# Two pairs of the second stage's fronts, the KS loads and the zero fills moved into the first stage's block; first pair loaded first; spare matmuls ahead of three waits

## What was changed

- The first stage's loads: rows 0 and 1 of X and of C first, each with a semaphore; C moves to SyncE's queue and in two parts; three weights that only the output needs are counted apart. VectorE takes the moments of the first pair ahead of the rest. ScalarE runs one exp at the start.
- The tiles of the second stage's fronts are held by a class Front and the PSUM banks are shared, so that the fronts of pairs 0 and 1 can run in the first stage's block between its last rounds; those of pairs 2 and 3 stay in the second stage's block. The weights that the fronts derive are made in the first two rounds. The moments and 1/std of X are taken pair by pair.
- SyncE's program of the second stage (KS loads and zero fills) moves to the end of its program in the first stage's block.
- TensorE runs 5 spare matmuls (128x128, fp32) ahead of the scores, 10 ahead of the values and 10 ahead of the output projection of each pair.

The diff, cut to its core:

```diff
         @block.sync
         def _(sp):
-            sp.dma_start(X[:, 0:2, :], x[0:2].rearrange("b p t -> p b t")).then_inc(sx, 16)
-            sp.dma_start(X[:, 2:NB, :], x[2:NB].rearrange("b p t -> p b t")).then_inc(sx, 16)
+            sp.dma_start(X[:, 0:2, :], x[0:2].rearrange("b p t -> p b t")).then_inc(sx[0], 16)
+            sp.dma_start(C[:, 0:2, :], ctx_in[0:2].rearrange("b p t -> p b t")).then_inc(sw, 16)
+            sp.dma_start(X[:, 2:NB, :], x[2:NB].rearrange("b p t -> p b t")).then_inc(sx[1], 16)
+            sp.dma_start(C[:, 2:NB, :], ctx_in[2:NB].rearrange("b p t -> p b t")).then_inc(sc_, 16)
...
             sp.dma_start(route.bias[:, :], router_bias.partition_broadcast(P)).then_inc(route.s_w, 16)
+            sp.wait_ge(shared.s_kd, 16 * 8)
+            for j, part in enumerate(KPART):
+                sp.dma_start(shared.KS[16 * j:16 * (j + 1), :, :, :], shared.kd[:, part, :, :, :]).then_inc(shared.s_kin, 16)
+            sp.wait_ge(front.s_lp, 2)
+            sp.dma_start(shared.KS[96:99, :, :, :].rearrange("j b h t -> j b (h t)"), shared.one3[:, :].unsqueeze(1).broadcast_to([3, NB, 8 * T])).then_inc(shared.s_kin, 16)
+            sp.wait_ge(front.s_lp, 3)
+            per = N_TILES // 6
+            for j, rows in [(j, shared.XG[i]) for i in range(2) for j in range(3)] + [(2, shared.YD[0]), (2, shared.YD[1])]:
+                sp.dma_start(rows[P * per * j:P * per * (j + 1), :].rearrange("(p t) d -> p t d", p=P), shared.zeros[:, :].unsqueeze(1).broadcast_to([P, per, T])).then_inc(shared.s_zeroed, 16)
...
         @block.scalar
-            act.wait_ge(sw, 7 * 16)
+            act.wait_ge(s_id, 3)
+            nc.scalar.activation(warm[:, :], half[:, 0:1], ACT.Exp)
+            act.wait_ge(sw, 5 * 16)
...
+            for i in range(NP):
+                theta_phi(i)
                 if i >= 2:
                     relu(i - 2)
+                exps(i)
+                if i:
+                    take_pT(i - 1)
                     attended(i - 1)
+            normed(0)
+            take_pT(NP - 1)
+            previous(0)
+            relu(NP - 2)
+            attended(NP - 1)
+            silu(0)
+            normed(1)
+            take_projections(0)
+            previous(1)
+            take_projections(1)
+            relu(NP - 1)
+            silu(1)
+            take_projections(2)
+            take_projections(3)
...
         @block.vector
+                if i == 3:
+                    new_stats(0)
+                    moments_of_pair(0)
+            shift_of_pair(0)
+            layer_norm(NP - 2)
+            take_pT(NP - 1)
+            conv(0)
+            moments(NP - 1)
+            add_x(NP - 2)
+            new_stats(1)
+            moments_of_pair(1)
+            shift_of_pair(1)
+            layer_norm(NP - 1)
+            conv(1)
+            add_x(NP - 1)
+            new_stats(2)
+            moments_of_pair(2)
+            new_stats(3)
+            moments_of_pair(3)
...
         @block.tensor
+            def spare(bank, n):
+
+                for _ in range(n):
+                    nc.tensor.matmul(bank[:, 0:P], ident[:, :], ident[:, :], start=True, stop=True)
+
             def scores(i):
                 s = i % 2
-                pe.wait_ge(s_tps, i + 1)
                 if i:
                     pe.wait_ge(s_ex, i)
+                else:
+                    pe.wait_ge(s_id, 6)
+                spare(PS[2], 5)
+                pe.wait_ge(s_tps, i + 1)
...
+            def values(i):
+                s = i % 2
                 pe.wait_ge(s_gs, i + 1)
+                if i:
+                    pe.wait_ge(s_tv, i)
+                spare(PS[6], 10)
                 pe.wait_ge(s_pta, i + 1)
                 pe.wait_ge(s_ptd, i + 1)
...
             def project_out(i):
-                pe.wait_ge(s_h, i + 1)
+                if i == 0:
+                    pe.wait_ge(sw2, 3 * 16)
                 if i:
                     pe.wait_ge(s_xa, i)
+                spare(PS[7], 10)
+                pe.wait_ge(s_h, i + 1)
...
+            mean_over_rows(NP - 2)
+            attend(NP - 1)
+            turn(0)
+            values(NP - 1)
+            project_out(NP - 2)
+            project(0)
+            mean_over_rows(NP - 1)
+            turn(1)
+            project(1)
+            project_out(NP - 1)
+            project(2)
+            project(3)
 
 
 def stage_b(nc, shared):
...
-        @block.sync
-        def _(sp):
-            sp.wait_ge(shared.s_kd, 16 * 8)
-            for j, part in enumerate(KPART):
-                sp.dma_start(shared.KS[16 * j:16 * (j + 1), :, :, :], shared.kd[:, part, :, :, :]).then_inc(shared.s_kin, 16)
-            sp.wait_ge(s_one3, 1)
-            sp.dma_start(shared.KS[96:99, :, :, :].rearrange("j b h t -> j b (h t)"), one3[:, :].unsqueeze(1).broadcast_to([3, NB, 8 * T])).then_inc(shared.s_kin, 16)
-            sp.wait_ge(s_z, 1)
-            per = N_TILES // 6
-            for j, rows in [(j, shared.XG[i]) for i in range(2) for j in range(3)] + [(2, shared.YD[0]), (2, shared.YD[1])]:
-                sp.dma_start(rows[P * per * j:P * per * (j + 1), :].rearrange("(p t) d -> p t d", p=P), zeros[:, :].unsqueeze(1).broadcast_to([P, per, T])).then_inc(shared.s_zeroed, 16)
...
             dve.wait_ge(shared.s_btg, 16)
 
+            shift_of_pair(2)
+            shift_of_pair(3)
             absolute(0)
             rotate_q(0)
+            conv(2)
             choices(0)
+            conv(3)
             for i in range(4):
                 attend(i)
```

More of the change, by code:

```diff
@@ L111, in normed_rows @@
 def normed_rows(nc, r, dve, hh, X):
-    dve.wait_ge(r.s_rstd, hh + 4)
+    dve.wait_ge(r.s_rstd, hh + 8)
     for b in range(4 * hh, 4 * hh + 4):
@@ L201, in ranks, with __init__, moments_of_pair, shift_of_pair @@
     last.then_inc(r.s_rank, 1)
+class Front:
+    def __init__(f, sb, sem, shared):
+        L, H, DV = NB, 16, 16
+        f.rwd = sb("b_rwd", [P, H, DV])
+        f.wtmp = sb("b_wtmp", [P, 2, T])
+        f.wmean = sb("b_wmean", [P, 2, H])
+        f.lp1 = sb("b_lp1", [P, L, H])
+        f.mv = sb("b_mv", [P, L, 2])
+        f.vare = sb("b_vare", [P, L])
+        f.rstd = sb("b_rstd", [P, L])
+        f.shift = sb("b_shift", [P, L])
+        f.xn = sb("b_xn", [P, 2, 2, T])
+        f.XP = sb("b_XP", [P, 2, L + 1, P])
+        f.y = sb("b_y", [P, 2, 2, P])
+        f.xc = sb("b_xc", [P, 2, 2, 2, P])
+        f.Q = sb("b_Q", [P, L, P])
+        f.G = shared.WD0
+        f.D = sb("b_D", [P, L, H])
+        f.KV = shared.SHW[:, :].rearrange("p (l n) -> p l n", l=L)
+        f.s_lp, f.s_wd, f.s_shift = sem("b_consts"), sem("b_weights_ready"), sem("b_shift")
+        f.s_xn, f.s_t, f.s_xt, f.s_y, f.s_xc, f.s_p = (sem("b_" + n) for n in ("xn", "transposed", "prev_sb", "conv", "xc", "proj"))
+        f.s_qgd, f.s_kv = sem("b_qgd_sb"), sem("b_kv_sb")
+    def moments_of_pair(f, nc, link, stats, g):
+        for b in (2 * g, 2 * g + 1):
+            last = nc.vector.bn_aggr(f.mv[:, b, :], stats[:, b, :])
+        link(last)
+        return nc.vector.tensor_scalar(f.vare[:, 2 * g:2 * g + 2], f.mv[:, 2 * g:2 * g + 2, 1], EPS, None, ALU.add)
+    def shift_of_pair(f, nc, g):
+        ls = slice(2 * g, 2 * g + 2)
+        return nc.vector.scalar_tensor_tensor(f.shift[:, ls], f.mv[:, ls, 0], -1.0, f.rstd[:, ls], ALU.mult, ALU.mult)
+    def normed(f, nc, X, g):
+        for j in range(2):
+            l = 2 * g + j
+            last = nc.scalar.activation(f.xn[:, g % 2, j, :], X[:, l, :], ACT.Identity, bias=f.shift[:, l:l + 1], scale=f.rstd[:, l:l + 1])
+        return last
+    def turn(f, nc, banks, ident, g):
+        for c in range(2):
+            for j in range(2):
+                last = nc.tensor.transpose(banks[c][:, j * P:(j + 1) * P], f.xn[:, g % 2, j, c * P:(c + 1) * P], ident[:, :])
+        return last
+    def previous(f, nc, banks, cw, g):
+        for c in range(2):
+            last = nc.scalar.activation(f.XP[:, c, 1 + 2 * g:3 + 2 * g, :], banks[c][:, 0:256].rearrange("p (l b) -> p l b", l=2), ACT.Copy, scale=cw[:, c, 0:1])
+        return last
+    def conv(f, nc, banks, cw, g):
+        for c in range(2):
+            last = nc.vector.scalar_tensor_tensor(f.y[:, c, :, :], banks[c][:, 0:256].rearrange("p (l b) -> p l b", l=2), cw[:, c, 1:2],
+                                                  f.XP[:, c, 2 * g:2 * g + 2, :], ALU.mult, ALU.add)
+        return last
+    def project(f, nc, qg, kv, wa, wb, l):
+        g, j = l // 2, l % 2
+        for c in range(2):
+            nc.tensor.matmul(qg[:, 0:400], f.xc[:, g % 2, c, j, :], wa[:, c, :], start=(c == 0), stop=(c == 1))
+        for c in range(2):
+            last = nc.tensor.matmul(kv[:, 0:384], f.xc[:, g % 2, c, j, :], wb[:, c, :], start=(c == 0), stop=(c == 1))
+        return last
+    def take_projections(f, nc, qg, kv, l):
+        nc.scalar.activation(f.Q[:, l, :], qg[:, 0:P], ACT.Silu)
+        nc.scalar.activation(f.G[:, l, :], qg[:, P:P + T], ACT.Silu)
```

(247 more changed lines are left out.)

101 lines of the change are left out of this document (19 added, 82 removed).

## The program it belongs to

```python
x = x + _L0_xattn_ref(_layernorm(x, axis=-1), ctx_2048, ...)   # first stage
x = x + _L0_ffn_ref(_layernorm(x, axis=-1), ...)               # second stage
x = x + _L1_xattn_ref(_layernorm(x, axis=-1), ctx_2048, ctx_2048, L1_xattn_gamma)
x = x + _L1_ffn_ref(_layernorm(x, axis=-1), ...)

# first stage, per batch row:
scores = jnp.einsum('btl,bls->bts', theta_x, phi_x)
p = jax.nn.softmax(scores, axis=-1)
t_x = jnp.einsum('bts,bsl->blt', p, g_x)
h = relu((t_x - mu) * rsqrt(var + LN_EPS) * ln_gamma + ln_beta)
w_t = jnp.einsum('ol,blt->bot', out_w, h) + out_b[None, :, None]

# second stage:
x = silu(x_prev * conv_w[:, 0] + x * conv_w[:, 1])
q = silu(x @ Wq); k = x @ Wk; v = x @ Wv; g = x @ Wg
qk = tril(einsum('bhld,bhmd->bhlm', q_exp, k_exp)) * HDK ** (-0.5)
o = jnp.einsum('bhlm,bhmd->bhld', qk, v)
out = (silu(g) * headnorm(o)) @ Wout
```

## Where the time went without the edit

| What | Value |
|---|---|
| Time, median of 3 runs | 456.88 us (455.91 to 457.99) |
| The profiled execution's own time | 452.61 us |
| Its span | 451.0 us |
| Mean granted TensorE clock | 0.835 of full |
| Busy: TensorE, VectorE, ScalarE, GpSimd | 306.3, 260.2, 131.4, 125.0 us |
| Granted clock in 42 to 54, 54 to 66, 66 to 78, 78 to 90 us | 0.78, 0.50, 0.64, 0.50 |
| X, first two rows: from issue to landing | 2.9 us |
| C, all rows in one load: from issue to landing | 11.3 us |
| k_parts stores: from issue to landing | 4.6 us (median of 8) |
| Zero fills, 2,048 KB each: from issue to landing | 16.7 us (expert_rows_in, median of 6), 17.4 us (expert_rows_out, median of 2) |

### Its profile

One profiled execution on the slowest core, in us unless ns is written; L12 is line 12 of the kernel. 1 busy time (PEld: TensorE's weight loads), 2 busy tenths in 40 slices (PEclk: granted clock), 3 DMA queues, 4 the chain that ended last, 5 costly groups with the idle time before them and its releaser, 6 DMA issues. The chain is left out here.

```text
span 451.0 us, 6346 instructions
## 1 busy us (share of the span) xinstructions
PE 306.3 (68%) x2204; PEld 198.7 (44%) x2204; DVE 260.2 (58%) x579; ACT 131.4 (29%) x269; POOL 125.0 (28%) x169
## 2 busy tenths in 40 slices
PE   0665654199628760262589979698498998959882
PEld 0343332155316650110345546346376776746352
DVE  3265544516999957862368886568426643447144
ACT  0153310556320110010356656220026443414110
POOL 1724223403300006000001020047770003730472
PEclk9987856589788986555589999889879999998997
DMA  8201700898999900699143400295699994994333
GB/s 260 90 0 14 136 1 0 105 128 170 384 353 339 300 0 2 125 162 121 15 144 143 144 4 3 78 416 218 211 413 349 363 307 139 318 356 152 129 103 98
DMA packets 59717, 76.62 MB, mean 170 GB/s; under 512 B 5227, under 2 KB 55147, under 8 KB 57859
## 3 DMA queue, kind: packets, MB, share of 16 engines
q1 hardware_dynamic: 43171, 53.27, 40.1%
q10 hardware_dynamic: 13120, 13.47, 12.1%
q0 software_dynamic: 3392, 9.44, 6.3%
HBM read 41.37 MB, written 34.70 MB: 169 GB/s over the span
## 5 line engine op out<-in xcount | busy, mean ns | idle before, releaser
L1206 DVE TENSOR_REDUCE c_nm<-pm 128x2 f32<-128x512 f32 x64 | 41.0, 684 | 29.2 <-PE pm L1274 28.6
L1171 ACT ACTIVATE c_pT<-c_pe 128x1024 f32<-128x1024 f32 x32 | 32.7, 1024 | 40.1 <-PE c_pe L1293 40.1
L1524 POOL DMA_INDIRECT expert_rows_in<-XN,d_slots x32 | 31.9, 996 | 15.8 <-issue 15.8
L1293 PE MATMUL c_pe<-c_QS,KS 99*128 99x256 bf16 x128 | 20.9, 289 | 16.0 <-DMA c_QS<-max_parts 16.0
L962 PE MATMUL b_po<-WGU,ident 128*128 128x256 f32 x72 | 21.5, 452 | 14.0 <-DVE WGU L885 12.6
L1274 PE MATMUL pm<-KS,c_QS 96*128 96x256 bf16 x128 | 26.8, 322 | 5.9 <-DMA c_QS<-q_parts 3.2
L1812 PE MATMUL pm<-ident,d_xg 128*128 128x128 f32 x144 | 22.0, 302 | 10.5 <-DMA d_xg<-expert_rows_in 10.5
L962 PEld LDWEIGHTS b_po<-WGU,ident 128*128 128x128 f32 x72 | 15.7, 228 | 19.7 <-DVE WGU L885 15.5
L1701 DVE TENSOR_TENSOR d_sgs<-d_pgu,d_sgs 128x256 f32<-128x256 f32 x18 | 7.6, 425 | 28.1 <-ACT d_sgs L1579 28.0
L1820 PE MATMUL d_pgu<-d_WGU,d_xgT 128*64 128x128 f32 x384 | 23.6, 276 | 0.2 <-issue 0.2
L1132 POOL TENSOR_TENSOR c_nmr<-c_nmT,c_nms 16x128 f32<-16x128 f32 x8 | 3.3, 417 | 73.2 <-ACT c_nmT L1161 73.2
(11 more groups left out here) (283 smaller groups left out, 671.6 us busy)
## 6 DMA issues: line engine op xcount, KB each, us to landing
expert_rows_in<-b_zeros SPq DMA_DIRECT2D x6, 2048.0 KB, 16.7
d_xg<-expert_rows_in SPq DMA_DIRECT2D x18, 512.0 KB, 6.9
expert_rows_out<-d_hs ACTq DMA_DIRECT2D x16, 512.0 KB, 5.4
d_WGU<-w_gu_dram SPq DMA_DIRECT2D x3, 2048.0 KB, 10.9
expert_rows_out<-b_zeros SPq DMA_DIRECT2D x2, 2048.0 KB, 17.4
KS<-k_parts SPq DMA_DIRECT2D x6, 512.0 KB
d_WD<-w_down_turned_dram SPq DMA_DIRECT2D x3, 1024.0 KB, 13.3
c_QS<-q_parts ACTq DMA_DIRECT2D x6, 384.0 KB, 13.2
```

Source lines behind the costliest of these rows:

```text
L1171: nc.scalar.activation(pT[:, b % 2, u // 2, 4 * (u % 2):4 * (u % 2) + 4, :], PE2[u % 2][:, :].rearrange("p (h q) -> p h q", h=4), ACT.Exp, ...
L1206: nc.vector.tensor_reduce(nm[:, b % 2, h, :], PM[h % 2][:, :].rearrange("p (c l) -> p c l", c=NC), X_AXIS, ALU.max, negate=True).then_inc( ...
L1293: last = nc.tensor.matmul(PE2[u % 2][:, k * T:(k + 1) * T], KS[0:ROWS + 3, b, h0 + k, c * P:(c + 1) * P], QS[0:ROWS + 3, b, h0 + k, :], st ...
L1524: pool.indirect_dma_start(out=XG[hh][:, :], out_offset=bass.IndirectOffsetOnAxis(ap=slots[:, hh, i:i + 1], axis=0), in_=XN[:, HB * hh + i ...
```

## Timing with the edit

The edit cost 3.6% of the run time.

The changed kernel takes 473.46 us (470.36 to 475.57), the kernel before in the same comparison 456.62 us (455.91 to 457.99): a ratio of 1.036, 95% interval 1.030 to 1.042. It is slower by 16.8 us.

The account below looks back on a forecast made before the run. The prediction took SyncE's late arrival at the first stage's end as the bound: sums start at 118 + 9 = 127 us, 13.5 later, all behind unchanged, so 456.9 + 13.5 = 470.4 us; predicted 470, range 462 to 477.

Parts of the forecast that it names:

- its main cause: End of first stage: all engines meet there, and SyncE, held 66.2 us by KS loads and zero fills, arrives about 118.
- the earlier start: Start of first stage: with the first pair loaded first, TensorE starts 5 us before 15.31 us.
- the stretch up to the first sum: Second stage, from its start to VectorE's weighted sums: some 10 us, 9 in the final sum, instead of 32.6.
- the length of the first stage's compute: First stage's tail with two pairs' fronts moved in: lasts about as long as before, compute done near 77 us.
- not 118: End of first stage: SyncE begins its transfers at 51 to 52 us and reaches the meeting point at about 118.
- 127 was predicted: Second stage: the sums start at about 118 + 9 = 127 us instead of 113.67, 13.5 us later.
- The 430 us: Whole kernel by compute alone, some 27 us less; also the time if SyncE's issues don't hold the meeting point.
- Spare matmuls: TensorE's added matmuls: they give back about what they cost.

## Looking back

### Why the prediction was right

It said 470 us (462 to 477) against 456.9, and 473.46 was measured; its main cause is the measured one. Three of its terms were off by several microseconds: the earlier start, the stretch up to the first sum, and the length of the first stage's compute, which SyncE's late arrival hid.

**The main cause: SyncE arrives last at the end of the first stage's block, and everybody waits for it.** A block is one stage's part of the five engine programs, and the next begins only when all five have ended. The prediction read this from three numbers of the kernel before: SyncE waited 26.0 us there for the others, VectorE and SyncE began the second stage within 0.03 us, and SyncE was held for 66.2 us from its first KS load to its last fill's issue. After the change it is held from 57.77 to 123.85 us, 66.1 us. The other engines are done at 94.2 us and can't begin the second stage until 124.60 us. With the transfers put back in the second stage, and all else as changed, the kernel took 450.5 us, 23 us less and below the 455.5 of the kernel before. With the transfers moved alone, in the kernel before, it took 494.2 us (one run), 38.7 us more. Both ways it is this part that costs.

**Why SyncE is held.** The last two fills, 4.19 MB, took 12.10 us to issue, which is 347 GB/s; over 96 to 124 us the DMA engines moved 349 GB/s at a busy share of 1.05. The issue ran at the pace of the data. But the fills are not all of the 66 us. The second fill's issue alone lasted 27.13 us, and for most of it the DMA engines moved something else (busy times by stretch of the changed kernel, the last three columns again granted clock, DMA share and GB/s):

```profile
62.34 27.13 SPq L391 DMA_DIRECT2D expert_rows_in<-b_zeros  x1
...
62.00:82.00 20.00, 14.42 (x80) 12.02 (x81) 9.65 (x37) 6.80 (x15) 6.49 (x8) 0.83 1.11 129
86.00:94.00 8.00, 7.20 (x30) 4.52 (x28) 3.22 (x11) 2.47 (x10) 2.68 (x3) 1.00 1.07 363
```

From 62 to 82 us they were as busy as later and moved 129 GB/s, from 86 on 363. The six KS loads (3.1 MB) stand ahead of the fills in the queue; at 131 GB/s, the rate over most of that stretch, they would take 24 us (an estimate from their size and that rate). In the kernel before, the DMA engines moved 131 GB/s at a share of 1.13 from 94 to 106 us, at the same place in SyncE's program. So by this estimate over a third of what holds SyncE is the KS loads' data. Moving the fills or the KS loads alone was not tried.

The Trainium skill, on the page "Perfetto Trace Analysis" under "DMA Instruction — HWDGE (DVE, Sync)", says that the interval shown for such an instruction is the sequencer's wait for the descriptor generator, its work and the sequencer's own semaphore push, and that the data movement isn't in it. For the KS loads the trace agrees (six issued in 2.83 us, 3.1 MB in all). For the fills behind them the measurement decides: the last two intervals are as long as 4.19 MB take at the measured rate, so a long queue of data lengthens them.

**The gain up to the sums was real and was outweighed.** The prediction estimated that the second stage would need 9 to 10 us instead of 32.6 up to its first sum. It needs 13.4, because the convolution of pair 3, which stands ahead of the first sum on VectorE, comes late. The timeline of the changed kernel shows its chain, over TensorE and ScalarE (b_xn is the normed pair, b_XP the previous row's part of the convolution, b_y its result):

```profile
131.45 3.04 PE L264 MATMUL ps<-b_wa,b_xc 128*128 128x400 f32 x4 [3.49 <-ACT b_xc L941]
...
134.28 1.58 PE L266 MATMUL ps<-b_wb,b_xc 128*128 128x384 f32 x4
...
135.70 0.60 PE L247 MATMUL ps<-ident,b_xn 128*128 128x128 f32 x4
...
136.34 0.84 ACT L252 ACTIVATE b_XP<-ps,b_cw 128x256 f32<-128x256 f32 x2 [3.37 <-PE ps L247]
...
137.26 0.88 DVE L257 SCALAR_TENSOR_TENSOR b_y<-ps,b_cw,b_XP 128x256 f32<-128x256 f32 x2 [2.91 <-ACT b_XP L252]
```

The transposes of pair 3 (135.70) stand behind row 4's projections in TensorE's program (row 4 is the first of pair 2), and the first of these ran at half the clock: granted 0.50 from 131.4 to 134.0 us, 3.04 us where the same line takes 1.51 us from 136.13 at a granted clock of 1.00. Up to 126.84 us TensorE had done nothing for 33.7 us, and from there to 131.45 only 1.12 us of transposes. VectorE waited 2.91 us. The gain up to the first sum is 19.2 us; the later start costs 43.6. With the transfers put back the sums start at 107.9 us instead of 113.67, which is what the rest of the change gives when nothing hides it (102.7 without the spare matmuls).

**The term that failed: an earlier start of 5 us.** TensorE's first matmul did come 7.4 us earlier (7.91 against 15.31 us). But its second group needs the normed rows, and those stood behind the moments of the other six rows in VectorE's program, whose load landed at 9.91 us; that group began at 13.41 instead of 16.22 us. Five spare matmuls (ten rows in the trace) then took 2.42 us ahead of the scores, where the next ten rows of the same line took 1.38; the profile lists a granted clock of 1.00 for both. The scores began 1.0 us earlier than before (18.57 against 19.57). What SyncE waits for, though, is GpSimd's last split of the context, and this stands in GpSimd's program behind the first pair's norm, for which GpSimd waits for VectorE. First line before, second after:

```profile
35.96 0.57 POOL L339 TENSOR_TENSOR trs<-tm,half 128x1 f32<-128x1 f32 x1 [10.20 <-DVE tm L467]
38.37 0.56 POOL L440 TENSOR_TENSOR trs<-tm,half 128x1 f32<-128x1 f32 x1 [9.33 <-DVE tm L605]
```

In both kernels the k_parts stores begin 6.3 to 6.4 us after that, at 42.30 us before and 44.73 after. So of the 5 us nothing arrived, and SyncE was through at 123.85 us, not 118. Together with 13.4 us instead of 9 from there to the first sum, and 0.75 us between, the first sum came at 138.1 us, where 127 was predicted: 11 us too late.

**The term that failed unseen: the length of the first stage's compute.** The prediction took two more fronts in the first stage's tail for nothing (it should last about as long as before) and put the end of compute near 77 us. It ended at 94.2 us, 17 us later than predicted (before the change at 80.76). About 4 us of that are the spare matmuls (without them it ended at 89.82 us, and with the transfers put back as well at 88.76), about 5 the start that didn't come earlier. What is left, some 8 us by this estimate, falls on the moved fronts and was not taken apart. SyncE, which arrives at 123.85 us, hid all of it, so the forecast held without this step being right. The 430 us that the prediction gave for compute alone do show it: with the transfers put back 450.5 us were measured, and 447.4 without the spare matmuls.

**What made the total come out nearer than its terms.** The sum was built on the medians and the profiled executions differ from those: the profile of before (452.6 us) lies 4 us below its median, that of after on its median. From the first sum to the end the profile after is 3.5 us shorter as well (333.8 against 337.3). Terms that were 11 us too low became an error of 3 us by these two differences, and not by a correct account: that the total came out so near is luck.

**Spare matmuls.** The prediction took them as break-even. Without them the first stage's compute ended 4.4 us earlier, and with the transfers put back 4.0 us. In the whole time it doesn't show beyond the spread of the runs: with the transfers put back the kernel took 447.4 instead of 450.5 us, with SyncE's transfers left in the first stage 476.3 instead of 473.5.

**Left open.** Whether the k_parts stores really begin later than before is not shown. They began at 44.73 us in the changed kernel and at 43.12 in the one with the transfers put back, whose programs are the same up to there; without the spare matmuls at 44.43 and 45.70, and at 45.58 in the kernel with the transfers moved alone, whose first stage up to there differs from that of before (42.30) by two memsets on GpSimd. Two executions of the same work differ by up to 1.6 us, so neither the spare matmuls nor VectorE's slower products (below) can be made out as a cause. Nor was it tried to split the fills.

### What to carry to other kernels

Where the programs of all engines end together, a queue that issues long transfers is one of the engines that must arrive: before moving its work into an earlier block, add up how long the issues hold it, not only when the data is wanted. A wait that shows for one engine at such a point (here 26.0 us) is its slack, and work that is longer than the slack (here 66 us against 26) becomes everybody's wait. Ask for each term of a forecast whether the outcome can test it: here a first stage 17 us longer than assumed stayed hidden behind SyncE. Big background fills need a place that has room on both sides: in the first stage they held the others for 30 us, and with the second stage shortened their landing cost 5.5 us at the third (7.9 when the first stage ended 4.0 us earlier).

### What the runs showed of the hardware that was not expected

- SyncE's issue of 2 MB fills in a row runs at the data's pace: the last two 6.0 and 6.1 us each, 347 GB/s. The six KS loads before the fills went out in 2.83 us and the first fill in 0.67 us; the second fill's issue then took 27.1 us (24.6 in the kernel before). The queue takes some issues at once and then holds the engine until data ahead of them has gone.
- The DMA engines can be fully busy at very different rates: 129 GB/s at a share of 1.11 from 62 to 82 us, right after the six KS loads were issued, and 363 GB/s at a share of 1.07 from 86 to 94 us, with the fills.
- The granted clock was 0.91 from 54 to 90 us with 100 spare matmuls in the kernel and 0.86 without, SyncE's transfers in the second stage both times. In the changed kernel without them, with SyncE's transfers still in the first stage, it was 0.72 in the same stretch, although TensorE's program there is the same as in the run with 0.86. These two profiles differ by more than the spare matmuls bring; whether the transfers beside have a part in it is not shown.
- Four products on VectorE (128x256, fp32) took the longer, the more GpSimd work ran beside them: in the kernel before 1.14 us with none (from 31.14 and from 54.31 us), 1.49 us with a GpSimd operation beside their first 0.55 us, 2.12 us with 1.2 us of GpSimd work beside them (from 41.09), and after the change 3.10 us with GpSimd operations beside them nearly all along. It was not tried apart.
